# Chunk 0 of x first, k's weights in a transfer of their own, 13 identity products, ten homes for probabilities

### What is the reference?

```python
xn = layernorm(x)                                  # x: 1 x 2048 x 128, f32
q, k, v = xn @ Wq.T, xn @ Wk.T, xn @ Wv.T          # 16 heads of 64, 4 key/value heads
probs = softmax(q @ k.T * 64 ** -0.5 + causal)     # each k/v head serves 4 query heads
att = (probs @ v) @ Wo.T
shared = gelu(xn @ sw1 + sb1) @ sw2 + sb2
gate = top2(softmax(xn @ gate_w + gate_b))         # 8 experts
routed = sum_e gate[e] * (gelu(xn @ w1[e] + b1[e]) @ w2[e] + b2[e])
out = x + att + shared + routed
```

### Which lines change?

Chunk 0 of x is loaded ahead of the own rows, and VectorE does its statistics and normalisation first, with the own rows' steps in between. The weights of k get a transfer and a semaphore of their own ahead of q's. The number of identity products falls from 18 to 13. The ring has ten homes instead of nine: chunks 0 and 1 of x become one once they are transposed, and the scratch output of the masked maxima moves from chunk 0 to `minus`. The order of events is new throughout; shown here is its first part.

```diff
-NP = 9
-WARM = 18
+NP = 10
+WARM = 13
 ORDER = events("""
-    L0 L1 X-1 L2 Q0.0 X0 H0 I0.0 H1 H2 Q0.1 K0.0 Q0.2 H3 H4 W Q0.3 Z1 J0.0 X1 I0.1 G M0.0.0.0 M0.1.0.0 M0.0.1.0
-    F0 M0.1.1.0 I0.2 K0.1 M0.0.2.0 Q1.0 T0 J0.1 F1 M0.1.2.0 M0.0.3.0 M0.1.3.0 F2 M0.0.2.1 I0.3 F3 F4 M0.1.2.1
-    T1 T2 M0.0.3.1 M0.1.3.1 T3 V0.0 Q1.1 T4 R0.0 I1.0 R0.1 T5 T6 K1.0 L3 V0.1 V1.0 S0.0 K1.1 T7 J1.0 V1.1 I1.1
+    L0 L1 X0 L2 H0 X-1 K0.0 Q0.0 H1 Q0.1 Q0.2 H2 W H3 J0.0 Q0.3 H4 X1 Z1 I0.0 I0.1 I0.2 F0 G M0.0.0.0 M0.1.0.0
+    M0.0.1.0 M0.1.1.0 K0.1 J0.1 M0.0.2.0 Q1.0 M0.1.2.0 F1 F2 M0.0.3.0 I0.3 I1.0 F3 M0.1.3.0 M0.0.2.1 T0 F4 T1
+    T2 M0.1.2.1 M0.0.3.1 Q1.1 M0.1.3.1 K1.0 T3 L3 R0.0 T4 T5 T6 R0.1 T7 J1.0 T8 V0.0 Z2 V0.1 V1.0 K1.1 S0.0 T9
...
         x_sb = sb("x_sb", [P, XT, D])
-        junk = x_sb[:, NO:NO + CH, :].rearrange("p t d -> p (t d)")
...
-        pT = sb("pT", [P, NP - 3, 2, W])
+        pT = sb("pT", [P, NP - 4, 2, W])
...
+        junk = minus
...
             n = RING.index(u) % NP
-            if n < NP - 3:
+            if n < NP - 4:
                 return pT[:, n]
-            if n == NP - 1:
-                return x_sb[:, NO + 2 * CH:XT, :].rearrange("p (e t) d -> p e (t d)", e=2)
-            return wq_sb[:, :, :] if n == NP - 3 else w1_pad[:, 0:2 * W].rearrange("p (e c) -> p e c", e=2)
+            if n >= NP - 2:
+                at = NO + 2 * CH * (n - NP + 2)
+                return x_sb[:, at:at + 2 * CH, :].rearrange("p (e t) d -> p e (t d)", e=2)
+            return wq_sb[:, :, :] if n == NP - 4 else w1_pad[:, 0:2 * W].rearrange("p (e c) -> p e c", e=2)
...
+            load_x(0)
             sp.dma_start(x_sb[:, 0:NO, :], xo.rearrange("(t p) d -> p t d", p=P)).then_inc(x_in[0], 16)
-            load_x(0)
+            sp.dma_start(wk_sb, wkvg[:, 0:KV * HD]).then_inc(wk_in, 16)
             sp.dma_start(wq_sb[:, 0, :], wq[:, 0, :]).then_inc(wq_in[0], 16)
-            sp.dma_start(wkvg_sb[:, :], wkvg).then_inc(wkvg_in, 16)
+            sp.dma_start(wkvg_sb[:, KV * HD:], wkvg[:, KV * HD:]).then_inc(wvg_in, 16)
             load_x(1)
...
+            def first_and_own():
+
+                now, own = LNPARTS[1], LNPARTS[0]
+                dve.wait_ge(x_in[1], 16)
+                for t in range(now.start, now.stop):
+                    last = spread(t)
+                last.then_inc(ln_step, 1)
...
+                dve.wait_ge(x_in[0], 16)
                 for t in range(NO):
                     last = spread(t)
                 last.then_inc(own_step, 1)
+                dve.wait_ge(std_ready, 1)
+                nc.vector.reciprocal(r0[:, now], std[:, now]).then_inc(ln_step, 1)
...
+                dve.wait_ge(ln_step, 7)
+                normalised(NO, x_sb[:, NO, :])
                 dve.wait_ge(own_step, 4)
-                nc.vector.tensor_tensor(r1[:, tiles], r0[:, tiles], r0[:, tiles], ALU.mult).then_inc(own_step, 1)
-                dve.wait_ge(x_in[1], 16)
-                spread(now.start)
+                nc.vector.tensor_tensor(r1[:, own], r0[:, own], r0[:, own], ALU.mult).then_inc(own_step, 1)
+                normalised(NO + 1, x_sb[:, NO + 1, :])
...
+                normalised(NO + 3, x_sb[:, NO + 3, :]).then_inc(xn_ready, 1)
                 dve.wait_ge(own_step, 7)
+                for t in range(NO):
+                    last = normalised(t, xno[:, t, :])
+                last.then_inc(xn_ready, 1)
...
                 if kind == "K":
                     _, p, c = e
-                    pe.wait_ge(xnT_ready, c + 2)
-                    pe.wait_ge(wkvg_in, 16)
+                    pe.wait_ge(xnT_ready, nth(("X", c)))
+                    pe.wait_ge(wk_in, 16)
```

More of the change, by code:

```diff
@@ L115 @@
 ORDER = events("""
-    L0 L1 X-1 L2 Q0.0 X0 H0 I0.0 H1 H2 Q0.1 K0.0 Q0.2 H3 H4 W Q0.3 Z1 J0.0 X1 I0.1 G M0.0.0.0 M0.1.0.0 M0.0.1.0
-    F0 M0.1.1.0 I0.2 K0.1 M0.0.2.0 Q1.0 T0 J0.1 F1 M0.1.2.0 M0.0.3.0 M0.1.3.0 F2 M0.0.2.1 I0.3 F3 F4 M0.1.2.1
-    T1 T2 M0.0.3.1 M0.1.3.1 T3 V0.0 Q1.1 T4 R0.0 I1.0 R0.1 T5 T6 K1.0 L3 V0.1 V1.0 S0.0 K1.1 T7 J1.0 V1.1 I1.1
-    T8 T9 M1.0.0.0 S0.1 S1.0 S1.1 J1.1 M1.1.0.0 M1.0.1.0 A0 M1.1.1.0 S2.0 M1.0.2.0 S2.1 M1.1.2.0 S3.0 M1.0.3.0
-    S3.1 M1.1.3.0 S4.0 M1.0.2.1 Z2 X2 M1.1.2.1 S4.1 A1 Z3 B1 C A2 M1.0.3.1 K0.2 M1.1.3.1 P0 V2.0 R1.0 R1.1 J0.2
@@ L121 @@
[L121 to L130, removed]
@@ L131 @@
-    Y2 Y3 S27.0 B26 S27.1 S28.0 B27 S28.1 P25 D2 N2 B28 B29 S29.0 S29.1 S30.0 S30.1 Y4 S31.0 S31.1 S32.0 O2
-    S32.1 S33.0 S33.1 P26 S34.0 A31 S34.1 B30 B31 S35.0 A32 B32 A33 S35.1 B33 P27 P28 A34 P29 B34 P30 P31 D3
-    P32 P33 A35 N3 P34 P35 O3
+    L0 L1 X0 L2 H0 X-1 K0.0 Q0.0 H1 Q0.1 Q0.2 H2 W H3 J0.0 Q0.3 H4 X1 Z1 I0.0 I0.1 I0.2 F0 G M0.0.0.0 M0.1.0.0
+    M0.0.1.0 M0.1.1.0 K0.1 J0.1 M0.0.2.0 Q1.0 M0.1.2.0 F1 F2 M0.0.3.0 I0.3 I1.0 F3 M0.1.3.0 M0.0.2.1 T0 F4 T1
+    T2 M0.1.2.1 M0.0.3.1 Q1.1 M0.1.3.1 K1.0 T3 L3 R0.0 T4 T5 T6 R0.1 T7 J1.0 T8 V0.0 Z2 V0.1 V1.0 K1.1 S0.0 T9
@@ new lines @@
+    M1.0.0.0 M1.1.0.0 V1.1 S0.1 S1.0 J1.1 M1.0.1.0 S1.1 A0 M1.1.1.0 M1.0.2.0 S2.0 I1.1 S2.1 Z3 M1.1.2.0
+    M1.0.3.0 A1 S3.0 S3.1 M1.1.3.0 X2 M1.0.2.1 A2 B1 S4.0 A3 S4.1 C M1.1.2.1 V2.0 M1.0.3.1 B2 K0.2 M1.1.3.1 P0
+    R1.0 R1.1 V2.1 X3 J0.2 M2.0.4.0 S5.0 M2.1.4.0 S5.1 A4 B3 M2.0.5.0 K0.3 M2.1.5.0 P1 A5 P2 M2.0.6.0 M2.1.6.0
+    M2.0.7.0 P3 M2.1.7.0 M2.0.4.1 M2.1.4.1 J0.3 S6.0 M2.0.5.1 S6.1 B4 M2.1.5.1 M2.0.6.1 B6 S7.0 M2.1.6.1
+    M2.0.7.1 P4 M2.1.7.1 V3.0 A6 M2.0.4.2 M3.0.4.0 S7.1 M2.1.4.2 M2.0.5.2 S8.0 M2.1.5.2 S8.1 B7 M2.0.6.2 S9.0
@@ new lines @@
+    B8 M2.1.6.2 B9 S9.1 M2.0.7.2 M2.1.7.2 M2.0.6.3 P5 A7 M2.1.6.3 M2.0.7.3 P6 A8 P7 M2.1.7.3 R2.0 A9 P8 R2.1 D0
+    P9 V3.1 S10.0 N0 S10.1 B11 S11.0 K1.2 S11.1 J1.2 S12.0 S12.1 M3.1.4.0 O0 B12 M3.0.5.0 S13.0 M3.1.5.0 S13.1
+    M3.0.6.0 M3.1.6.0 B13 S14.0 M3.0.7.0 S14.1 M3.1.7.0 S15.0 B14 B15 M3.0.4.1 D1 P10 P11 P12 N1 P13 M3.1.4.1
+    S15.1 M3.0.5.1 B16 S16.0 S16.1 O1 M3.1.5.1 M3.0.6.1 S17.0 M3.1.6.1 S17.1 M3.0.7.1 S18.0 B17 K1.3 M3.1.7.1
+    M3.0.4.2 P14 J1.3 P15 M3.1.4.2 M3.0.5.2 S18.1 M3.1.5.2 S19.0 M3.0.6.2 S19.1 M3.1.6.2 S20.0 M3.0.7.2 S20.1
@@ L134 @@
+    M3.1.7.2 B18 S21.0 M3.0.6.3 S21.1 M3.1.6.3 S22.0 M3.0.7.3 M3.1.7.3 P16 B19 A18 P17 R3.0 R3.1 B20 S22.1 Y0
+    S23.0 S23.1 S24.0 A19 B21 A20 Y1 S24.1 A21 P18 P19 P20 P21 P22 P23 B22 A22 P24 S25.0 S25.1 B24 B25 Y2 S26.0
+    S26.1 Y3 B26 S27.0 S27.1 B27 S28.0 S28.1 D2 P25 N2 S29.0 S29.1 S30.0 S30.1 Y4 B28 S31.0 B29 B30 S31.1 S32.0
+    S32.1 O2 S33.0 A31 A32 S33.1 P26 S34.0 B31 S34.1 S35.0 S35.1 B32 P27 A33 A34 B33 P28 P29 P30 P31 D3 B34 A35
+    P32 P33 P34 P35 N3 O3
 """)
@@ L136 @@
 assert ORDER.index(("O", PAIRS - 1)) < ORDER.index(("Y", 0)) < ORDER.index(("Y", 4)) < ORDER.index(("O", PAIRS))
-assert [e[1:] for e in KINDS["X"]] == [(c,) for c in range(-1, NC)]
+assert [e[1] for e in KINDS["X"]] == [0, -1, 1, 2, 3]
 assert [e[1] for e in KINDS["B"]] == SUMMED
@@ L290, in layer @@
         wq_in = [sem(f"wq_in{p}") for p in range(PAIRS)]
-        wkvg_in, w1_in, w2_in, wo_in, masks_in = map(sem, ("wkvg_in", "w1_in", "w2_in", "wo_in", "masks_in"))
+        wk_in, wvg_in, w1_in, w2_in, wo_in, masks_in = map(sem, ("wk_in", "wvg_in", "w1_in", "w2_in", "wo_in", "masks_in"))
         kh1_in = [[sem(f"kh1_in{p}_{c}") for c in range(NC)] for p in range(PAIRS)]
@@ L538, in _ @@
                 if kind == "L" and e[1] < 2:
-                    k = e[1]
-                    act.wait_ge(*((ln_step, LN * (k - 1) + 2) if k else (own_step, 2)))
+                    k = 1 - e[1]
+                    act.wait_ge(*((ln_step, 2) if k else (own_step, 2)))
                     nc.scalar.activation(std[:, LNPARTS[k]], mv[:, LNPARTS[k], 1], ACT.Sqrt,
@@ L636, in spread, with normalised @@
                 return nc.vector.bn_stats(stats[:, t, :], x_sb[:, t, :])
-            def own_and_first_statistics():
-                tiles, now = LNPARTS[0], LNPARTS[1]
+            def normalised(t, to):
+                return nc.vector.tensor_scalar(to, x_sb[:, t, :], mv[:, t, 0:1], rstd[:, t:t + 1], ALU.subtract, ALU.mult)
+            def first_and_own():
[4 more added lines that the diff above has]
+                last.then_inc(ln_step, 1)
+                dve.wait_ge(ln_step, 1)
+                for t in range(now.start, now.stop):
+                    last = nc.vector.bn_aggr(mv[:, t, :], stats[:, t, :])
+                last.then_inc(ln_step, 1)
+                dve.wait_ge(ln_step, 2)
+                nc.vector.tensor_scalar(vare[:, now], mv[:, now, 1], EPS, -0.5, ALU.add, ALU.mult).then_inc(ln_step, 1)
                 dve.wait_ge(x_in[0], 16)
@@ L648, in own_and_first_statistics @@
                 last.then_inc(own_step, 1)
+                dve.wait_ge(ln_step, 4)
+                nc.vector.tensor_tensor(r1[:, now], r0[:, now], r0[:, now], ALU.mult).then_inc(ln_step, 1)
                 dve.wait_ge(own_step, 2)
-                nc.vector.tensor_scalar(vare[:, tiles], mv[:, tiles, 1], EPS, -0.5, ALU.add, ALU.mult).then_inc(own_step, 1)
-                dve.wait_ge(std_ready, 1)
```

(38 more changed lines are left out.)

### What does the profiler show before the change?

How to read it: one execution, slowest core, us unless ns; L and a number is a source line. 1 busy time by engine, 2 the same in 40 slices (tenths; PEclk the granted TensorE clock), 3 DMA queues, 4 the chain that set the end, 5 groups by cost and what they waited for, 6 DMA issues and landing times.

```text
span 145.4 us, 2369 instructions; the slowest of 8 cores (144.3 to 145.4 us)
## 1 busy us (share of the span) xinstructions
PE 138.9 (96%) x762; PEld 95.6 (66%) x762; DVE 112.8 (78%) x274; ACT 76.3 (52%) x114; POOL 69.3 (48%) x64
## 2 busy tenths in 40 slices
PE   4989999999999999999999999999999999999983
PEld 4965878768848467665578548487775575875342
DVE  1867899978997889998479778988373598999551
ACT  4118989998577702260578525646452057554030
POOL 3000007068979997207980089999669960000000
PEclk9999999999999999999999999999999999999999
DMA  5699612074003030000003000030000000000000
GB/s 112 160 296 365 204 28 54 0 179 112 5 0 72 0 72 0 7 0 2 0 0 72 5 0 0 0 72 5 0 0 0 0 0 0 5 18 0 2 0 23
DMA packets 3758, 6.79 MB, mean 47 GB/s; under 512 B 665, under 2 KB 1314, under 8 KB 3746
## 3 DMA queue, kind: packets, MB, share of 16 engines
q1 hardware_dynamic: 3746, 6.64, 16.8%
HBM read 3.85 MB, written 0.13 MB: 27 GB/s over the span
## 4 chain that ended last, share of the span: by engine, by line
PE 85%; DVE 9%; POOL 2%; issue 1%; ACT 0%; DVEq 0%; POOLq 0%
PE od L1043 20%; PE st L1030 10%; PE st L1031 10%; DVE part L812 6%; PE free L975 6%; PE free L907 5%; PE free L1052 3%; PE od L1069 3%; PE od L952 2%; PE od L975 2%; PE free L1005 2%; DVE x_sb L816 2%; PE free L960 2%; PE free L987 2%; PE free L952 2%; POOL x_sb L438 2%
## 5 line engine op out<-in xcount | busy, mean ns | idle before, releaser
L514 POOL TENSOR_TENSOR acc<-acc,pT 128x1024 f32<-128x1024 f32 (+7 forms) x20 | 34.3, 1715 | 10.5 <-PE od L1043 7.8
L615 ACT ACTIVATE pT<-st 128x1024 f32<-128x1024 f32 (+1 forms) x23 | 22.2, 970 | 26.7 <-PE st L1031 26.5
L1030 PE MATMUL st<-q_hh,k_hl 128*128 128x512 f32 (+4 forms) x96 | 33.2, 351 | 0.0
L1031 PE MATMUL st<-q_lm,k_h 65*128 65x512 f32 (+4 forms) x96 | 30.3, 342 | 0.0
L812 DVE TENSOR_REDUCE part<-free 128x1 f32<-128x512 f32 (+1 forms) x33 | 21.3, 675 | 1.4 <-PE free L975 1.3
L1030 PEld LDWEIGHTS st<-q_hh,k_hl 128*128 128x128 f32 x96 | 18.2, 190 | 5.2 <-issue 2.7
L1043 PE MATMUL od<-pT,v_sb 128*64 128x512 f32 (+7 forms) x128 | 21.4, 460 | 0.0
L975 PE MATMUL free<-k_hl,q_hh 128*128 128x512 f32 (+1 forms) x52 | 20.9, 434 | 0.3 <-ACT v_sb L587 0.2
L1031 PEld LDWEIGHTS st<-q_lm,k_h 65*128 65x128 f32 x96 | 18.2, 189 | 2.4 <-issue 0.2
L865 DVE TENSOR_TENSOR acc<-acc,pT 128x1024 f32<-128x1024 f32 (+6 forms) x11 | 11.2, 1019 | 4.4 <-PE od L1043 3.9
L1043 PEld LDWEIGHTS od<-pT,v_sb 128*64 128x64 f32 x128 | 8.0, 136 | 9.3 <-issue 7.5
(11 more groups left out here) (187 smaller groups left out, 250.7 us busy)
## 6 DMA issues: line engine op xcount, KB each, us to landing
k_h<-k_hl SPq DMA_DIRECT2D x16, 128.0 KB, 2.3
x_sb<-in_x SPq DMA_DIRECT2D x4, 256.0 KB, 7.9
w_sb<-in_w1b SPq DMA_DIRECT2D x1, 580.5 KB, 8.9
w_sb<-in_w SPq DMA_DIRECT2D x1, 576.0 KB
wq_sb<-in_wq SPq DMA_DIRECT2D x2, 256.0 KB, 7.1
wo_sb<-in_wo SPq DMA_DIRECT2D x1, 512.0 KB, 10.2
q_hh<-q_hh SPq DMA_DIRECT2D x2, 256.0 KB, 3.5
wkvg_sb<-in_wkvg SPq DMA_DIRECT2D x1, 264.0 KB, 6.2
```

The lines of the kernel that those rows point to most:

```text
L514: pool.tensor_tensor(total, total, probs(u)[:, :, at:at + w], ALU.add).then_inc(pool_added, 1)
L615: nc.scalar.activation(probs(u)[:, :, lo:], st[u % 2][:, :, lo:], ACT.Exp, scale=SCALE).then_inc(exp_ready, 1)
L1030: mm(dst, k_hl[:, kv, keys], q_hh[:, kv, cols], start=True, stop=False)
L1031: last = mm(dst, k_h1[:, kv, keys], q_lm[:, kv, cols], start=False, stop=True)
```

### What were the times without the change?

| | |
|---|---|
| time, median of 3 runs | 147.82 us (147.21 to 168.76) |
| profiled execution | 147.22 us, span 145.4 us |
| TensorE products busy | 138.9 us, 96% of the span |
| VectorE busy | 112.8 us, 78% |
| ScalarE, GpSimd busy | 76.3 us, 69.3 us |
| chain that ended last | TensorE 85%, VectorE 9%, GpSimd 2% |

### Faster or slower?

Slower: a run takes 2.2% more time than it did.

The changed kernel takes 150.56 us (median of three executions, 149.78 to 151.99) against 147.75 us before (here and below the median of the runs of before that stand beside it; 147.67 here without one of 168.76 us). Over single executions the ratio is 1.0221, with a 95% interval of 1.0168 to 1.0273; that of the two medians is 1.019. The forecast was 146.9 us, within 145.4 to 148.4. In some executions one or more pairs of cores are granted a clock of about 0.81, in the profiled ones from some 14 us to the end, and the whole takes over 160 us; these are left out of the times and ratios, and where few or no others were left, as in three of the experiments, the spans of the other cores are read.

A forecast was written before the change was run, and what follows sets the result against it. TensorE's chain of waits, nearly without a gap from 9 to about 140 us, was taken as the bound, so the start decides; 147.8 less 0.8 (start) and 0.1 (tenth home) gives 146.9 us, between 145.4 and 148.4.

The forecast's parts named there:

- the TensorE sequence is otherwise as full as before: At the start, no new gaps on TensorE; first score maximum's product moves from 16.04 us to about 15.2.
- a fall of TensorE's clock: Rival: pause after 13 identity products halves the rate for 4.5 us, costs 2.3, about 149.2 us; slower by over 2%: 0.06.
- The identity products do end earlier: At the start, cutting five of 18 identity products ends them about 1.2 us earlier, near 7.7 us against 8.94.
- The transposes then start: At the start, the first transposes on TensorE begin near 7.9 us against 8.78, with VectorE's normalisation as the limit.
- The nine row maxima in a row: At 53.44 us VectorE sets the pace for 5.47 us of the chain; the new sequence leaves this as it is.
- the start: Work up to the first score maximum's product, which comes earlier; 0.8 us of gain carried through to the end.
- the tenth home: One more home in the ring gains 0.1 us, since ScalarE mostly waits for scores and not for a home.

### Why was the prediction wrong?

**The main cause.** The new list makes TensorE's q products wait for chunk 1 of x. ScalarE must take chunk 1's square root before it copies the transposed own rows, from which q is made. On the slowest core chunk 1's transfer is issued at 3.09 us, its statistics begin at 10.00, and the copy of the own rows, which could have run from 8.7 us on, ran at 11.53. TensorE stood still for 2.06 us ahead of the q products; after that pause the clock fell to 0.50 to 0.55 on three of eight cores, and 16 q products took 3.57 us instead of 1.90. Chunk 1 lands hardly later than it did (its statistics began at 9.29 to 9.96 us before and at 8.71 to 10.33 now); what is new is who waits for it. With nothing moved but chunk 1's load, to third place, the four cores of the profiled execution that kept the full clock ended at 144.1 to 144.8 us instead of 144.9 to 147.9. With that move and the 18 identity products of before, the kernel took 147.59 us, where the change took 150.56 and the kernel before 147.75. One move in the list did not cure it: with the square root put behind the copy and nothing else changed, TensorE stopped at chunk 1's own transposes instead, 1.93 us on the slowest core, and the kernel took 150.06 us.

**The step that failed: "the TensorE sequence is otherwise as full as before".** From that the forecast moved the first product for the row maxima from 16.04 to about 15.2 us; it came at 15.98 to 18.96. On the slowest core that is 3.76 us later than forecast, and the wait of 2.06 us and the 1.67 us of slower q products make 3.73 of it; with chunk 1 loaded early the same core reached it at 15.32. I followed TensorE's own list and VectorE's work, but not the place of the square root in ScalarE's list, though the two lists differ there. Timeline of the kernel before, on its slowest core:

```profile
9.19 0.38 ACT L547 ACTIVATE xnoT<-st 128x256 f32<-128x256 f32 x1 [3.16 <-PE st L920]
9.29 0.87 DVE L636 BATCH_NORM_STATS2 stats<-x_sb 128x6 f32<-128x128 f32 x4 [1.19 <-DMA x_sb<-in_x]
...
10.76 0.60 ACT L555 ACTIVATE q_hh<-st 128x512 fp32r<-128x512 f32 x1 [1.18 <-PE st L933]
...
11.34 0.60 ACT L549 ACTIVATE xnT<-st 128x512 f32<-128x512 f32 x1
...
11.83 0.29 ACT L536 ACTIVATE std<-mv,eps 128x4 f32<-128x4 f32 x1
```

There the root (the last line) came after the own rows' copy, the first q copy and chunk 0's copy, so a chunk 1 whose statistics began at 9.29 us held up none of these. Putting the root ahead of these three copies in the kernel before, and changing nothing else, took it from 147.75 to 152.16 us.

**The lower clock.** I had named a fall of TensorE's clock as the way to a slower kernel, but at the wrong place and size: after the 13 identity products, at 2.3 us. That price came from the slow first products of the kernel before, and their window shows a granted clock of 1.00, so the rows did not show that it was the clock. Ahead of the first transposes TensorE waited at most 0.97 us, 0.26 on the slowest core, and the clock stayed at 1.00 there. The pause that mattered began 2.7 us after the identity products (at 9.88 us, after k's products), and the fall cost the slowest core 1.67 us in 16 q products. With nine more identity products in the pause the clock stayed at 1.00, and the kernel took 148.98 us: of the loss of 2.81 us, some 1.6 are the clock's by these medians, and the rest is the wait less what the change gains elsewhere. The chance of 0.06 for slower by over 2% followed from having no such wait in the sum.

**What held.** The identity products do end earlier (7.16 us on the slowest core, 7.7 forecast). The transposes then start at 7.42 us against 8.78 before. The nine row maxima in a row that VectorE paces stay at 5.47 us.

**The small gains were too large even without the wait.** I had priced the start at 0.8 us and the tenth home at 0.1. With chunk 1 loaded early the four cores at full clock reach the first product for the row maxima at 15.27 to 15.91 us, against 15.10 to 16.18 on the eight cores before. One reason lies in the list: the products for the first two experts, 0.87 us in the chain of waits, now stand ahead of it and came after it before. For the same reason the stretch from there to the end, 128.9 us against 129.1 to 129.4, is no gain of the later sequence: it has shrunk by less than the products that left it. The kernel with chunk 1 early and 18 identity products stands at 0.9983 of before (0.9965 to 1.0001), so no run shows a gain from the tenth home.

### What carries over to other kernels?

When a list orders the work of several engines, check a move on each engine's list: an instruction that waits for a late transfer stops all that follows it on its own engine, and what follows may be the copy that feeds TensorE. A transfer that lands about when it always did can become the limit because a reordered list puts other work behind the instruction that waits for it; here issuing it earlier cured that, and two tries at moving the waits did not. A pause of TensorE at the start can cost more than its length (here 2.06 us of waiting and 1.67 of slower products), since the clock may fall after it; the granted clock of each core shows whether it did.

### What did the runs show of the hardware that was not expected?

Pauses of like length ended differently. In one profiled execution of the changed kernel, core 6 paused 2.18 us and core 0 1.89 us ahead of the q products and stayed at 1.00, while core 7 fell to 0.55 from 13 to 16 us after 1.47 us. So the length of that pause alone did not tell which core falls, and with eight cores the slowest of them sets the time. The Trainium skill has, in "TensorE: Matmul & The Clock Gate", section "What's actually happening", that "the default state is throttled, and activity releases the throttle"; the trace agrees in that, with nine identity products, whose results nobody reads, in that pause, the clock stayed at 1.00 on all eight cores (on core 4 the q products began 2.4 us after k's product).
